# Inverse root of the norms on GpSimd: Newton rounds on single columns, two chained steps in place of four

### What does this kernel compute?

```python
def _layernorm(x, axis=-1, eps=1e-05):
    m = jnp.mean(x, axis=axis, keepdims=True)
    v = jnp.var(x, axis=axis, keepdims=True)
    return (x - m) / jnp.sqrt(v + eps)
...
def _L0_ffn_ref(x, norm_scale, wg, bg, w1, b1, w2, b2):
    ...
    xn = xf * jax.lax.rsqrt(jnp.mean(xf * xf, axis=-1, keepdims=True) + EPS) * norm_scale
```

### What does the change do?

The variance is now stored as minus half of variance plus epsilon, which is the factor that a Newton round needs; the constant of the guess is moved to fit that number's bits. A round takes y to y x (1.5 + y x y x v), v being the stored number. It is done on single columns: the first operation multiplies y by y and by v, where the second y and v are operands taken from a column (one value per partition), the second adds 1.5 and multiplies by y. The columns of one step don't wait for one another; only the last of them is linked to the next step. A round has 2 chained steps with 2 operations each (4 in f0) in place of 4 chained operations. A root has 13 operations as before (25 in f0).

```diff
-ROOT_GUESS = float(0x5F3759DF)
+
+ROOT_GUESS = float(0x5F3759DF - 0x40400000)
...
-                    dve.tensor_scalar(var[:, lane, 1, :], v, 1.0 + LN_EPS, LN_EPS * LN_EPS, ALU.mult, ALU.add)
-                dve.tensor_scalar(var[:, lane, 0, :], v, LN_EPS, None, ALU.add).then_inc(v_stats.s, 1)
+                    dve.tensor_scalar(var[:, lane, 1, :], v, -0.5 * (1.0 + LN_EPS), -0.5 * LN_EPS * LN_EPS, ALU.mult, ALU.add)
+                dve.tensor_scalar(var[:, lane, 0, :], v, -0.5, -0.5 * LN_EPS, ALU.mult, ALU.add).then_inc(v_stats.s, 1)
...
                 y, v, tmp = rstd[:, lane, kinds, :], var[:, lane, kinds, :], nt[:, lane, kinds, :]
+                columns = [(k, t) for k in range(2 if s == "f0" else 1) for t in range(TT)]
                 after(v_stats, s, b)
                 link(pool.tensor_scalar(y.bitcast(I32), v.bitcast(I32), -0.5, ROOT_GUESS, ALU.mult, ALU.add))
                 for i in range(3):
-                    link(pool.tensor_tensor(tmp, y, y, ALU.mult))
-                    link(pool.tensor_tensor(tmp, tmp, v, ALU.mult))
-                    link(pool.tensor_scalar(tmp, tmp, -0.5, 1.5, ALU.mult, ALU.add))
-                    ins = pool.tensor_tensor(y, y, tmp, ALU.mult)
+                    for k, t in columns:
+                        own = y[:, k, t:t + 1]
+                        ins = pool.tensor_scalar(tmp[:, k, t:t + 1], own, own, v[:, k, t:t + 1], ALU.mult, ALU.mult)
+                    link(ins)
+                    for k, t in columns:
+                        own = y[:, k, t:t + 1]
+                        ins = pool.tensor_scalar(own, tmp[:, k, t:t + 1], 1.5, own, ALU.add, ALU.mult)
                     if i < 2:
                         link(ins)
                 ins.then_inc(rstd_ready.s, 1)
```

### What does the profiler show before the change?

One profiled execution on the slowest core, in us unless ns is written; L12 is line 12 of the kernel. 1 busy time (PEld: TensorE's weight loads), 2 busy tenths in 40 slices (PEclk: granted clock), 3 DMA queues, 4 the chain that ended last, 5 costly groups with the idle time before them and its releaser, 6 DMA issues.

```text
span 4171.4 us, 77110 instructions
## 1 busy us (share of the span) xinstructions
PE 3472.2 (83%) x27060; PEld 2580.5 (62%) x27060; DVE 2871.5 (69%) x8713; ACT 1567.4 (38%) x3422; POOL 836.3 (20%) x2836
## 2 busy tenths in 40 slices
PE   3666678888788789999999999976799998897667
PEld 1333467767444678888666666654688886454346
DVE  4776478888678456666888888856444445886566
ACT  1555554554355224444211111124433333453443
POOL 2111256676111220000001000011100000111123
PEclk8998579999899679999999999988899999998889
DMA  3111000000221000000010000011000001211110
GB/s 115 45 43 26 1 1 12 1 1 11 79 52 44 1 1 9 1 1 1 1 43 1 1 1 1 8 31 44 15 1 1 1 1 32 51 48 38 44 39 20
DMA packets 163957, 90.56 MB, mean 22 GB/s; under 512 B 48662, under 2 KB 160278, under 8 KB 162934
## 3 DMA queue, kind: packets, MB, share of 16 engines
q1 hardware_dynamic: 162570, 70.97, 6.9%
q10 hardware_dynamic: 1008, 14.65, 0.9%
HBM read 27.97 MB, written 2.30 MB: 7 GB/s over the span
## 4 chain that ended last, share of the span: by engine, by line
PE 49%; DVE 26%; issue 7%; POOL 6%; ACT 6%; SPq 4%; DMA 2%; DVEq 0%; ACTq 0%; POOLq 0%
PE banks L967 10%; PE banks L948 8%; PE banks L950 8%; SPq L1918 3%; DVE negm L1439 3%; PE banks L1064 3%; ACT work L1094 2%; PE banks L849 2%; POOL work L1841 2%; DVE negm L1436 2%; ACT work L1131 2%; PE banks L1052 2%; PE banks L825 1%; DVE k_stack L1788 1%; PE banks L662 1%
## 5 line engine op out<-in xcount | busy, mean ns | idle before, releaser
L967 PEld LDWEIGHTS banks<-weights,work 128*128 128x128 f32 (+1 forms) x4096 | 599.0, 196 | 109.8 <-DVE work L1664 36.8
L967 PE MATMUL banks<-weights,work 128*128 128x128 f32 (+1 forms) x4096 | 630.9, 284 | 28.3 <-ACT work L1200 21.9
L948 PE MATMUL banks<-xnT,weights 128*128 128x256 f32 x1984 | 616.0, 395 | 24.8 <-ACT work L1200 21.1
L1826 POOL TENSOR_SCALAR rstd<-var 128x2 int32<-128x2 int32 (+1 forms) x192 | 38.0, 198 | 2967.3 <-DVE var L1336 2965.2
L1131 ACT ACTIVATE work<-banks 128x384 f32<-128x384 f32 (+1 forms) x896 | 426.1, 536 | 371.0 <-PE banks L754 120.6
L950 PE MATMUL banks<-xnT,weights 128*128 128x256 f32 x1856 | 563.6, 386 | 0.0
L1094 ACT ACTIVATE work<-banks 128x512 f32<-128x512 f32 (+3 forms) x432 | 219.5, 515 | 634.7 <-PE banks L1019 412.7
L950 PEld LDWEIGHTS banks<-xnT,weights 128*128 128x128 f32 x1856 | 360.7, 194 | 51.3
L948 PEld LDWEIGHTS banks<-xnT,weights 128*128 128x128 f32 x1984 | 321.1, 196 | 49.1 <-ACT work L1200 24.2
L1685 DVE SCALAR_TENSOR_TENSOR x<-banks,gates,x 128x128 f32<-128x128 f32 x960 | 287.9, 344 | 57.9 <-PE banks L967 46.3
L1841 POOL TENSOR_SCALAR work<-work 128x256 f32<-128x256 f32 x256 | 293.0, 1144 | 141.7 <-ACT work L1198 128.4
(11 more groups left out here) (256 smaller groups left out, 6510.0 us busy)
## 6 DMA issues: line engine op xcount, KB each, us to landing
q_stack<-work SPq DMA_DIRECT2D x480, 64.0 KB, 2.0
k_stack<-work SPq DMA_DIRECT2D x288, 64.0 KB, 2.0
q_stack<-in_rows_q SPq DMA_DIRECT2D x100, 64.0 KB, 2.2
weights<-in_packed ACTq DMA_DIRECT2D x1, 4226.0 KB, 13.7
weights<-in_packed ACTq DMA_DIRECT2D x1, 3932.0 KB, 14.2
weights<-in_packed ACTq DMA_DIRECT2D x1, 3168.5 KB, 13.5
k_stack<-work SPq DMA_DIRECT2D x192, 16.0 KB, 1.8
q_stack<-negmT SPq DMA_DIRECT2D x160, 12.0 KB
```

What stands on the lines that cost most here:

```text
L948: mm = pe.matmul(ps[:, 0:SEQ], w(f"{f}_w1")[:, c * P:(c + 1) * P], xnT[:, lane, :], start=True, stop=True)
L967: mm = pe.matmul(banks_t[:, acc, t * P:(t + 1) * P], hid[p0:p1, lane, chunk % 3, t * P:(t + 1) * P], w(f"{f}_w2")[p0:p1, chunk * P:(chunk ...
```

### How long did it take before?

| what | value |
|---|---|
| median of 3 executions | 4171.1 us (4167.09 to 4178.86) |
| the profiled execution | 4173.23 us, span 4171.4 us |
| mean granted TensorE clock | 0.918 |
| TensorE busy | 3472.2 us (83%) |
| VectorE busy | 2871.5 us (69%) |
| ScalarE busy | 1567.4 us (38%) |
| GpSimd busy | 836.3 us (20%), 2836 instructions |

### What was expected?

The prediction took latency, not GpSimd's throughput, as the bound where the change acts. Shorter roots (-22 us) and longer f0 roots (+8 us) summed to -14 us, rounded to -15, giving 4156 us, range 4130 to 4182.

### Did it help?

Slower: a run takes 3.6% more time than it did.

The changed kernel takes 4318.55 us (median of 4 executions, 4313.76 to 4323.17) against 4169.1 us for the kernel before in the same rounds: a ratio of 1.0355, with a 95% interval of 1.0333 to 1.0377. It is 149 us slower. The profiled execution has a span of 4321.4 us and a mean granted TensorE clock of 0.895 (before 0.918).

The account below looks back on a forecast made before the run.

Parts of the forecast that it names:

- That the bound is latency and not GpSimd's throughput: Where the change acts, latency of chained operations was taken as the bound, with GpSimd busy for 20% of the span.
- A step of two columns at 0.275 + 0.147 = 0.42 us, a root of 2.8 us: In roots outside f0, six steps of two column operations each were to make a root 0.7 us shorter.
- The f0 roots, 1.0 us longer and half exposed, +8 us: In f0, four columns per step lengthen each of 16 roots by 1.0 us; half of 16 us exposed, +8 us.
- The path: 47 roots, a third of the gain given back: On the chain of waits, 47 roots could save 33 us; the next chain takes back a third, leaving -22 us.
- The strongest way to the other side: Column-operand operations on GpSimd last 0.30 us without overlap: root 4.8 us, kernel 4232 us; chance of slower 0.13.

### Why was the prediction wrong?

**The main cause.** The changed kernel is 149 us slower because the inverse root got longer, not shorter, and the normed rows of many units wait for it: 80 of the 192 roots lie on the chain of waits that ended last. An operation that takes values from a column takes 0.34 us with two such operands and 0.26 us with one, against 0.20 us for the operations that it replaced, and the operations of two columns overlap by only 0.02 us. A short root went from 3.53 to 4.32 us, an f0 root, with four columns, from 3.88 to 8.17 us. With constants in place of the columns' values and all else as changed (the roots are then not refined), a root took 2.71 us and the kernel 4129 us, faster than before (ratio 0.990); with one operation for all columns (only the first column's root is then right), 2.61 us and 4106 us. Lengthening the old root with chained operations of its own kind to 4.35 us (and f0's accordingly) gave 4308 us, so the root's length is enough to bring nine tenths of the loss.

**That the bound is latency and not GpSimd's throughput** was right. A root delayed by links alone cost nearly as much as one with long operations, and GpSimd was busy for 26% of the changed kernel's span.

**A step of two columns at 0.275 + 0.147 = 0.42 us, a root of 2.8 us.** This step failed, and it turned the sign. The interval of 0.147 us was read from operations that take no column operand, and for such it holds: with constants the second operation came 0.15 us after the first, and the root took 2.71 us. With column operands the second came 0.32 us after the first (0.24 us where only one operand is a column), and a step took 0.61 to 0.76 us from start to start. No row of the profile before showed an operation of this kind on GpSimd, and the price was taken from another kind.

The Trainium skill, "GPSIMD Engine Reference", section "Instruction dispatch", says that each instruction is dispatched by software on the engine's cores, at a cost of tens of cycles. No run here shows the dispatch by itself. What they show is that at these widths the number of columns costs nothing: 0.34 us on one, two and four columns, and 0.20 us on two and four. So what is paid for is the number of operations and of their column operands.

**The f0 roots, 1.0 us longer and half exposed, +8 us.** They were 4.3 us longer, and 54.7 / 16 = 3.4 us of each was exposed. The price of one operation failed here as well, four times in each step: with constants, and still four operations in each step, an f0 root took 4.90 us, near the 4.6 us forecast and 1.0 us longer than before. The chain of waits runs through the root and then through the chunk operation behind it on the same queue. With f0's roots back in the old form the kernel took 4260 us, 58 us less, of which 54 us in f0.

**The path: 47 roots, a third of the gain given back.** The 47 came of a misreading that did little harm: 165 us of GpSimd's operations on the chain were divided by the 3.52 us of a whole root, whose links the profile counts as "issue" and not as GpSimd. The chain of the kernel before runs through 66 roots, 51 short ones and 15 of f0. But a count of the roots on the chain, over the whole span, was too weak a guide for both sides. Outside f0, 0.79 us more per root cost 91 us, as much as 115 roots, while in 1708 us of the span, where 3 of 65 roots are on the chain, longer roots cost nothing. Two things are seen to add to it. Roots that weren't on the chain come onto it as they get longer: 64 short ones in place of 51, eleven of the thirteen new ones in a stretch of 1223 us that grew by 34 us. And TensorE is granted less clock: 0.86 in place of 0.94 in the first attention stage, 0.77 in place of 0.87 in the last, where the same eight matmuls took 1.71 us in place of 0.92 us. TensorE's busy time rose by 70 us with no instruction added. How the 91 us divide between the two wasn't measured.

Three added matmuls in each wait for normed rows of those two stages, with results that are overwritten, made the changed kernel 23 to 29 us faster and left the kernel before as it was (ratio 0.9999), so the clock cost a part of the loss. In the last of the two stages the time fell from 166.2 to 151.1 us with the clock at 0.90, in the first from 384.9 to 371.5 us with the clock at 0.88. That isn't the clock alone: in the last stage the filled kernel before took 6.0 us longer than unfilled (150.9 us), and no root of that stretch was on its chain any more. Two things stay open: in the first stage 7 us more than the roots explain are left between the two filled kernels, and a kernel with shorter roots (one operation for all columns) was granted 0.89 there, also less than the 0.94 of the kernel before. In the other stages the clock's share wasn't tried.

In the other direction the step was also off: the root with constants was 0.8 us shorter and f0's 1.0 us longer, almost what the prediction assumed, and brought 46 us, not 15.

**The strongest way to the other side** named the right mechanism, operations with column operands that last longer and hardly overlap. It had the root at 4.8 us, longer than it became, and the time at 4232 us, 87 us too low: it counted 47 roots, and left out the f0 roots and the clock. It was given too small a weight, 0.13 for any slower outcome: no row of the profile before spoke for 0.20 us per operation of the new form.

### What carries over to other kernels?

On a tiny tile GpSimd's price of an operation went by its column operands and not by its width (0.34 us on one, two and four columns): count operations, and before fusing two into one, find a row that shows the fused form on that engine. If a fusion needs one operation per column, compare the sum over the columns with the links saved, in each stage with its own number of columns. Where TensorE waits behind a latency chain, a longer chain can cost twice: once for itself and once for matmuls at the lower clock (1.71 us in place of 0.92 us here); read the granted clock of each stretch, not its mean. And count the operations on the chain stretch by stretch: a share of the whole span says neither where a longer step costs nothing nor how many more will come onto the chain.

### What did the runs show of the hardware?

- A tensor-by-scalar operation on GpSimd took 0.19 us with constants, 0.264 us with one operand from a column and 0.340 us with two: about 0.075 us for each column operand, the same on 128x1, 128x2 and 128x4. Independent ones followed each other after 0.15 us with constants, after 0.24 us with one column operand and after 0.32 us with two. A chained one came 0.08 us after the end of one without column operands, 0.10 us after the end of one with them.
- TensorE was granted 0.77 in place of 0.87 in the sixth stretch (the last attention stage), where it was idle for 53.0 in place of 45.2 us, and added matmuls in the waits raised it to 0.90. In the kernel before the same matmuls left it as it was (0.87 and 0.86). The Trainium skill, "TensorE: Matmul & The Clock Gate", section "What's actually happening", says that the low clock is the default and that activity releases it; the 0.77 and 0.90 of the changed kernel agree.
- Some operations on GpSimd take over 1 us. In the kernel before, GpSimd's timeline has:

```profile
1974.93 1.17 POOL L1830 TENSOR_SCALAR newton<-newton 128x2 f32<-128x2 f32 x1
1976.19 1.06 POOL L1831 TENSOR_TENSOR rstd<-rstd,newton 128x2 f32<-128x2 f32 x1
```

and VectorE's timeline of the same time:

```profile
1974.84 1.21 DVE L1735 TENSOR_TENSOR q_stack<-work,k_padded 128x1024 f32<-128x1024 f32 x1
1975.97 1.22 DVE L1735 TENSOR_TENSOR k_stack<-work,k_padded 128x1024 f32<-128x1024 f32 x1
```

Each ends within 0.1 us after a VectorE operation that reads two tensors. The Trainium skill, "SBUF — State Buffer", section "SBUF: two separate sides", has such a VectorE operation and GpSimd share one pair of ports as an exclusive lock, and the rows agree. In this stage the roots grew from 5.40 to 7.01 us with the change, and it cost nothing: the first root of the stage starts 89.4 us later than before, and the first one after it 89.6 us later.
